# Global attention: row scores two banks wide, column scores one bank wide, value products copied out by ScalarE

### What is the reference?

```python
B, S, D, H = (2, 512, 256, 16); HD = D // H      # x is (8, 1024, 256)
qkv = jnp.einsum('bsd,ed->bse', x, qkv_w) + qkv_b
q, k, v = ...                                    # each (b, H, s, HD)
scores = jnp.einsum('bhqe,bhke->bhqk', q, k) * scale
attn = jax.nn.softmax(scores, axis=-1)
out = jnp.einsum('bhqk,bhke->bhqe', attn, v)
```

### What was edited?

Per turn, the four row matmuls become two pairs, each pair filling a two-bank buffer of 1024 keys, and one `tensor_reduce` per pair writes the negated maximum directly. The four column matmuls each fill a one-bank buffer, and four exponentials of one head (512 columns) replace two of two heads. TensorE's order within a turn changes from column 0, column 1, row, row, column 2, column 3, row, values, row to column 0, column 1, row pair, column 2, values of the turn before, column 3, row pair. Two copies of the value products per iteration move from VectorE to ScalarE. The split of the maxima takes five small VectorE operations instead of six. PSUM use stays at eight banks.

```diff
-        row_ps = [st.ps(f"row_ps{i}", [P, CH]) for i in range(2)]
-        col_ps = [st.ps(f"col_ps{i}", [P, 2, CH]) for i in range(2)]
+        row_ps = [st.ps(f"row_ps{i}", [P, 2, CH]) for i in range(2)]
+        col_ps = [st.ps(f"col_ps{i}", [P, CH]) for i in range(2)]
...
                 pe.wait_ge(maxed, t * UNITS + u + 1)
-                pe.matmul(row_ps[u % 2][:], q1[p][0:ROWS, h, qt * P:(qt + 1) * P],
-                          k1[p][0:ROWS, h, half * CH:(half + 1) * CH], start=True, stop=True).then_inc(row_mm, 1)
+                for half in range(2):
+                    mm = pe.matmul(row_ps[u % 2][:, half], q1[p][0:ROWS, h, qt * P:(qt + 1) * P],
+                                   k1[p][0:ROWS, h, half * CH:(half + 1) * CH], start=True, stop=True)
+                mm.then_inc(row_mm, 1)
...
+                pe.wait_ge(exped, t * EXPS + 4 * m + h + 1)
+                pe.matmul(col_ps[h % 2][:], k2[p][0:K2, h, kt * P:(kt + 1) * P],
+                          q2[p][0:K2, h, qc * CH:(qc + 1) * CH], start=True, stop=True).then_inc(col_mm, 1)
...
-                for s in range(STEPS):
-                    for j in range(2):
-                        col_scores(t, k, p, s, j)
-                    for j in range(2):
-                        ahead = unit(t, k, p, 2 * s + j)
-                        if ahead:
-                            row_scores(*ahead)
-                        if j == 0:
-                            v_step(t, k, p, s)
+                for m in range(TURNS):
+                    col_scores(t, k, p, m, 0)
+                    col_scores(t, k, p, m, 1)
+                    ahead = unit(t, k, p, 2 * m)
+                    if ahead:
+                        row_scores(*ahead)
+                    col_scores(t, k, p, m, 2)
+                    v_step(t, k, p, m)
+                    col_scores(t, k, p, m, 3)
+                    ahead = unit(t, k, p, 2 * m + 1)
+                    if ahead:
+                        row_scores(*ahead)
...
+            def copy_o(t, qc):
+                act.wait_ge(v_mm, t * TURNS + (qc + 1) * KT + V_CREDIT)
+                act.wait_ge(turned, t * 2 + qc + 1)
+                act.copy(o_sb[qc][:], o_ps[:]).then_inc(o_read, 1)
...
+                act.activation(probs[m % 4][:, h], col_ps[h % 2][:], ACT.Exp,
                                scale=float(EA) ** -0.5).then_inc(exped, 1)
...
-                ve.tensor_reduce(half_max[:, u // 2, u % 2:u % 2 + 1], row_ps[u % 2][:], AXX, ALU.max
-                                 ).then_inc(maxed, 1)
+                ve.tensor_reduce(neg_max[p][:, u:u + 1], row_ps[u % 2][:].rearrange("r a n -> r (a n)"), AXX, ALU.max,
+                                 negate=True).then_inc(maxed, 1)
```

More of the change, by code:

```diff
@@ L236, in attn_core @@
 def attn_core(nc, parts, values, ident, heads_out):
-    UNITS = 4 * KT * 2
-    STEPS = 2 * KT * 2
-    TURNS = STEPS // 2
+    UNITS = 4 * KT
+    TURNS = 2 * KT
+    EXPS = 4 * TURNS
     HALF = UNITS // 2
-    TURN_SHIFT_AT = 20
-    COPY_AT = (2, 18)
-    TURN_AT = (3, 22)
+    TURN_SHIFT_AT = 11
+    COPY_AT = (1, 9)
+    TURN_AT = (2, 12)
     V_CREDIT = 2 * TURNS + 4
@@ L262, in attn_core @@
         probs = [st.sb(f"probs{i}", [P, 4, CH]) for i in range(4)]
-        half_max = st.sb("half_max", [P, 4 * KT, 2])
-        neg_max = st.sb("neg_max", [P, 4 * KT])
+        neg_max = [st.sb(f"neg_max{i}", [P, 4 * KT]) for i in range(2)]
         left = st.sb("left", [P, 4 * KT])
+        least = st.sb("least", [P, 4 * KT])
         shift = st.sb("shift", [P, SHIFT_ROWS, 4 * KT], BF16)
@@ L368, in row_scores @@
             def row_scores(t, k, p, u):
-                h, qt, half = u // (2 * KT), u // 2 % KT, u % 2
+                h, qt = u // KT, u % KT
                 if u == 0:
@@ L372, in row_scores @@
                 pe.wait_ge(maxed, t * UNITS + u + 1)
-                pe.matmul(row_ps[u % 2][:], q1[p][0:ROWS, h, qt * P:(qt + 1) * P],
-                          k1[p][0:ROWS, h, half * CH:(half + 1) * CH], start=True, stop=True).then_inc(row_mm, 1)
+                for half in range(2):
+                    mm = pe.matmul(row_ps[u % 2][:, half], q1[p][0:ROWS, h, qt * P:(qt + 1) * P],
+                                   k1[p][0:ROWS, h, half * CH:(half + 1) * CH], start=True, stop=True)
+                mm.then_inc(row_mm, 1)
             def turn_shift(t, k, p):
-                pe.wait_ge(dve, t * 6 + 6)
+                pe.wait_ge(dve, t * 5 + 5)
                 if not (isinstance(t, int) and t == 0):
@@ L380, in turn_shift, with col_scores @@
                 pe.transpose(misc_bf, shift[:].rearrange("r j x -> r (j x)"), idb[:]).then_inc(shift_mm, 1)
-            def col_scores(t, k, p, s, j):
-                qc, kt, pair = s // (2 * KT), s // 2 % KT, s % 2
-                if s == 0 and j == 0:
+            def col_scores(t, k, p, m, h):
+                qc, kt = m // KT, m % KT
+                if m == 0 and h == 0:
                     pe.wait_ge(in2[p], k * 208 + 208)
                     pe.wait_ge(shift_in[p], k * 48 + 48)
-                if j == 0:
[L388 to L393, removed]
+                pe.wait_ge(exped, t * EXPS + 4 * m + h + 1)
+                pe.matmul(col_ps[h % 2][:], k2[p][0:K2, h, kt * P:(kt + 1) * P],
+                          q2[p][0:K2, h, qc * CH:(qc + 1) * CH], start=True, stop=True).then_inc(col_mm, 1)
             def times_v(t, k, p, m):
@@ L398, in times_v @@
                     pe.wait_ge(o_read, t * 2 + qc + 1)
-                pe.wait_ge(exped, t * STEPS + 2 * m + 4)
+                pe.wait_ge(exped, t * EXPS + 4 * m + 6)
                 for h in range(4):
@@ L403, in times_v, with v_step @@
                 mm.then_inc(v_mm, 1)
[L405 to L411, removed]
+            def v_step(t, k, p, m):
+                if m > 0:
+                    times_v(t, k, p, m - 1)
                 elif not (isinstance(t, int) and t == 0):
-                    times_v(t - 1, k + p - 1, 1 - p, TURNS + m)
+                    times_v(t - 1, k + p - 1, 1 - p, TURNS - 1)
             def turn_back(t, qc):
@@ L426, in body @@
                 last = isinstance(t, int) and t == NI - 1
-                for s in range(STEPS):
-                    for j in range(2):
-                        col_scores(t, k, p, s, j)
-                    for j in range(2):
-                        ahead = unit(t, k, p, 2 * s + j)
-                        if ahead:
-                            row_scores(*ahead)
-                        if j == 0:
-                            v_step(t, k, p, s)
-                    if s == TURN_AT[0] and not first:
+                for m in range(TURNS):
[10 more added lines that the diff above has]
+                        row_scores(*ahead)
+                    if m == TURN_AT[0] and not first:
                         turn_back(t - 1, 1)
-                    if s == TURN_AT[1]:
+                    if m == TURN_AT[1]:
                         turn_back(t, 0)
-                    if s == TURN_SHIFT_AT and not last:
+                    if m == TURN_SHIFT_AT and not last:
                         turn_shift(t + 1, k + p, 1 - p)
@@ L454, in _ @@
             act.sem_inc(exped, 2)
+            act.sem_inc(o_read, 1)
             def copy_shift(t, k, p):
@@ L460, in copy_shift, with exp @@
                 act.copy(shift_t[p][:], misc_bf).then_inc(shift_ev, 1)
[L462 to L465, removed]
+            def copy_o(t, qc):
+                act.wait_ge(v_mm, t * TURNS + (qc + 1) * KT + V_CREDIT)
+                act.wait_ge(turned, t * 2 + qc + 1)
+                act.copy(o_sb[qc][:], o_ps[:]).then_inc(o_read, 1)
+            def exp(t, k, p, m, h):
+                act.wait_ge(col_mm, t * EXPS + 4 * m + h + 1)
+                if h == 0:
+                    act.wait_ge(v_mm, t * TURNS + m - 3 + V_CREDIT)
+                act.activation(probs[m % 4][:, h], col_ps[h % 2][:], ACT.Exp,
                                scale=float(EA) ** -0.5).then_inc(exped, 1)
             def body(t, k, p):
+                first = isinstance(t, int) and t == 0
                 last = isinstance(t, int) and t == NI - 1
-                for s in range(STEPS):
-                    exp(t, k, p, s)
-                    if s == TURN_SHIFT_AT and not last:
+                for m in range(TURNS):
+                    if m == COPY_AT[0] and not first:
+                        copy_o(t - 1, 1)
+                    if m == COPY_AT[1]:
+                        copy_o(t, 0)
+                    for h in range(4):
+                        exp(t, k, p, m, h)
+                    if m == TURN_SHIFT_AT and not last:
                         copy_shift(t + 1, k + p, 1 - p)
@@ L476, in _ @@
             pipelined(act, NI, [(body, 1)], peel=2)
+            copy_o(NI - 1, 1)
         @blk.gpsimd
@@ L487, in _, with row_max, split_max @@
             ve.sem_inc(normed, 2)
-            ve.sem_inc(o_read, 1)
             ve.wait_ge(const_in, 16)
```

(38 more changed lines are left out.)

### Where does the old version spend its time?

The page is one execution under the profiler, slowest core; times in us unless marked ns, Lnnn a source line. Parts: engine busy times, 40 slices in busy tenths (PEclk is TensorE's granted clock), DMA queues, the critical chain, the costliest instruction groups (busy, mean ns, idle before and its releaser), DMA issues. The chain is left out here.

```text
span 6561.4 us, 122940 instructions
## 1 busy us (share of the span) xinstructions
PE 5891.5 (90%) x34188; PEld 3326.0 (51%) x34188; DVE 4172.5 (64%) x11072; ACT 2923.3 (45%) x5749; POOL 1781.8 (27%) x1746
## 2 busy tenths in 40 slices
PE   8799999999996799999899799999899898888677
PEld 4222222222224466666555466666555465666566
DVE  6788888888774566666222466666333333888787
ACT  2166666666562466666111366666211122222266
POOL 2100000000003566666111266666311100222154
PEclk9799999999998899999899899999899998999888
DMA  7644444444435100100211101001212155232332
GB/s 234 134 73 73 73 73 73 73 75 75 72 61 148 54 29 28 31 29 27 69 51 42 40 30 30 28 29 31 75 61 64 42 184 186 79 83 83 89 97 81
DMA packets 571634, 477.35 MB, mean 73 GB/s; under 512 B 128029, under 2 KB 498513, under 8 KB 569425
## 3 DMA queue, kind: packets, MB, share of 16 engines
q1 hardware_dynamic: 571472, 475.68, 30.5%
HBM read 315.22 MB, written 159.48 MB: 72 GB/s over the span
## 5 line engine op out<-in xcount | busy, mean ns | idle before, releaser
L496 DVE TENSOR_REDUCE co_half_max<-co_row_ps 128x1 f32<-128x512 f32 x2048 | 1319.5, 687 | 322.5 <-PE co_row_ps L373 284.8
L465 ACT ACTIVATE co_probs<-co_col_ps 128x1024 f32<-128x1024 f32 x1024 | 1042.9, 1024 | 670.6 <-PE co_col_ps L390 643.6
L373 PE MATMUL co_row_ps<-co_k,co_q 96*128 96x512 bf16 x2048 | 811.4, 400 | 138.8 <-DVE co_half_max L496 52.4
L373 PEld LDWEIGHTS co_row_ps<-co_k,co_q 96*128 96x128 bf16 x2048 | 197.3, 96 | 1053.1 <-DVE co_half_max L496 937.8
L1066 POOL TENSOR_TENSOR wa_probs<-wa_probs,wa_recip 128x512 f32<-128x512 f32 x512 | 522.2, 1041 | 465.2 <-DVE wa_recip L1107 465.2
L1095 DVE CUSTOM_DVE_ANT_0 wa_sim<-wa_s_ps,wa_mask 128x256 f32<-128x256 f32 x1024 | 375.8, 414 | 402.1 <-PE wa_s_ps L926 383.0
L390 PE MATMUL co_col_ps<-co_q,co_k 99*128 99x512 bf16 x2048 | 619.2, 384 | 0.6
L987 ACT ACTIVATE wa_probs<-wa_sim,wa_low 128x256 f32<-128x256 f32 x1024 | 511.2, 502 | 193.5 <-DVE wa_low L1095 193.5
L401 PE MATMUL co_o_ps<-co_probs,co_v 128*32 128x512 f32 x4096 | 549.9, 609 | 11.6 <-DVE co_o_sb L522 11.1
L1340 ACT ACTIVATE gf_ge<-gf_g_ps,gf_bias 128x512 f32<-128x512 f32 x192 | 131.8, 687 | 824.5 <-PE gf_g_ps L1314 824.5
L679 POOL MEMSET cl_zero<- 8x256 f32 x1 | 0.3, 302 | 1778.4 <-POOLq L37 1778.4
(11 more groups left out here) (218 smaller groups left out, 9932.9 us busy)
## 6 DMA issues: line engine op xcount, KB each, us to landing
co_q<-qk_parts SPq DMA_DIRECT2D x384, 128.0 KB, 4.3
co_k<-qk_parts SPq DMA_DIRECT2D x384, 128.0 KB, 6.9
qk_parts<-pj_split SPq DMA_DIRECT2D x96, 256.0 KB, 2.8
rec<-tp_recs SPq DMA_DIRECT2D x16, 1028.0 KB, 6.8
ts_rc<-rec SPq DMA_DIRECT2D x64, 257.0 KB, 2.7
values<-pj_v SPq DMA_DIRECT2D x64, 256.0 KB, 3.6
co_v<-values SPq DMA_DIRECT2D x32, 512.0 KB, 9.1
wa_xr<-x SPq DMA_DIRECT2D x128, 128.0 KB, 2.0
```

The source lines that it names most:

```text
L373: pe.matmul(row_ps[u % 2][:], q1[p][0:ROWS, h, qt * P:(qt + 1) * P], k1[p][0:ROWS, h, half * CH:(half + 1) * CH], start=True, stop=True).t ...
L465: act.activation(probs[s // 2 % 4][:, 2 * (s % 2):2 * (s % 2) + 2], col_ps[s % 2][:], ACT.Exp, scale=float(EA) ** -0.5).then_inc(exped, 1)
L496: ve.tensor_reduce(half_max[:, u // 2, u % 2:u % 2 + 1], row_ps[u % 2][:], AXX, ALU.max).then_inc(maxed, 1)
```

### What were the times without the change?

| what | value |
|---|---|
| median of 3 runs | 6564.87 us (6560.09 to 6565.91) |
| the profiled execution's own time / its span | 6563.55 us / 6561.4 us |
| granted TensorE clock, mean of the span | 0.958 |
| from 400 to 1600 us (attention core): PE / DVE / ACT busy | 1112.4 / 969.1 / 727.7 us of 1200 |
| granted clock in those three stretches of 400 us | 0.99, 0.99, 0.98 |
| exponentials of two heads that ran in those 1200 us | 711, two per turn |
| idle before the row matmuls' weight loads there, ended by a maximum | 644.9 us |
| idle before the exponentials there, ended by a column matmul | 451.3 us |

### What was expected?

TensorE, with two loops of waiting round it, was taken to bound the core. Gains of 25 (steady turns), 32 (splits, normalizations) and 6 us (opening), less 18 (copies), summed to 45 to 50: 6518 us, range 6440 to 6572.

### Did it help?

Slower: a run takes 0.82% more time than it did.

The changed kernel takes 6616.42 us (6614.21 to 6625.03) beside 6565.01 us for the kernel before: a ratio of 1.0082, 95% interval 1.0065 to 1.0100, or 51 us slower.

The account below looks back on a forecast made before the run.

Parts of the forecast that it names:

- Steady turns: Attention core: a turn of 3.14 us falls to 3.08 to 3.10, gaining 0.05 x 512, about 25 us.
- the release: Attention core: handing column 0's buffer back for column 2 after its exponential costs about 0.12 us.
- VectorE off the path: Attention core: two wider maxima cost less than four at 0.687 us and the copy leaves VectorE, so it has slack.
- Splits, normalizations, copies and the opening: Core turns with splits and normalizations gain 32 us, copies on ScalarE give back 18, the opening bounded by maxima gains 6.
- The loop's edge: Attention core's loop: named among what lifts a mean turn to 3.38 us from a steady 3.14; no gain or loss forecast.
- The rival named: Core turns: exponentials of nearly 0.7 us and hand-overs 0.05 dearer add 0.15 x 512, giving 6593 us; slower had chance 0.15.

### Why was the prediction wrong?

The main cause of the 51 us is an engine's jump back to the start of its loop that falls into a burst of loads. The engine has to fetch instructions through DMA engines that are full of data, and stands still until they are free: 7.91 us at each of 13 jumps, where the jump that set the pace before cost 2.92. It goes on 1.31 to 1.33 us after the last instruction packet has ended, at all 13, and that packet starts only about when the loads end. Two experiments show it from both sides. With the load order changed so that no load was under way at the jump, ScalarE's program being the same, the stop fell to 2.44 us. With the kernel before given only the later place of its transposes back, which moves the loads onto VectorE's jump, that stop grew from 2.92 to 6.75 us and the kernel lost 74 us. With ScalarE's loop written out, the changed kernel took 6466.0 us, 150 less, of which 35 are shorter turns and the rest the jumps.

**The sum.** The longer stops are 13 x (7.91 less 2.92), 65 us. Beyond its stop each jump costs 1 to 2 us more: 1.0 by the run without ScalarE's loop, 1.4 by the run with half its jumps (6548.9 us), 1.8 by the kernel before with later transposes. That is 13 to 26 us; that it is TensorE at the lower clock after the stop fits the trace but is only argued. Together 78 to 91 us were lost. Measured were 51, so the rest of the change gained some 27 to 40 us; that number is a difference and was not measured alone.

**Steady turns, right but for size.** The prediction gave 3.08 to 3.10 us for a turn, from a column's wait for the exponential two before it; 3.127 was measured, 0.02 under before, not 0.05. The exponential took 0.597 us where 0.60 was estimated. From column 0 to column 2 the forecast had 1.22 and the trace has 1.15 (1021.01 to 1022.16): no run shows the 0.12 put down for the release, the column follows its exponential by 0.05. From column 2 to the value products it had 0.22, and the trace has 0.32 (1022.16 to 1022.48). Part of the length goes with ScalarE's loop: with it written out four exponentials in a row took 2.33 us instead of 2.41, and a turn 3.049.

**VectorE off the path, right.** Between 400 and 1600 us no wait of TensorE in the list ends on a maximum any more, where it was 645 us before. Splits, normalizations, copies and the opening, put at 20 us gained net, weren't measured one by one; with 10 us from the turns, 17 to 30 are left for them by the sum above.

**The loop's edge, the step that failed.** The prediction named "the loop's edge" among what makes the mean turn (3.38 us) longer than a steady one (3.14) and gave it no term in the sum: it was carried over unchanged. It changed in three ways. ScalarE's body grew from 200 to 308 instructions, which alone takes its jump from 0.24 to nearly 3 us (2.92 in the kernel before with 108 instructions added that nobody waits for, 2.44 with idle DMA engines). VectorE's shrank from 314 to 174, and its jump became cheap, 0.31. And the transposes back moved by 1.5 turns, which put the loads 6.0 us ahead of the jump instead of 12.1, across it, and that made the stop 7.91. The lengths of the loops, VectorE's stop and the place of the loads could be read before the run; that loads across a jump add 5 us could not. Without the collision the exchange of one dear jump for another would have been even and, by the sum above, the change a gain of some 27 to 40 us beside the 45 to 50 forecast. The kernel that would show it, the changed one with its transposes back in turn 11, was not run.

**The rival named, wrong too.** Slower was to come from exponentials of nearly 0.7 us and dearer hand-overs in every turn, 0.15 us more a turn. The exponential took 0.597 and a turn came out 0.03 to 0.05 over the forecast, still shorter than before: the loss sat in 13 places, not in 512 turns.

**Why a jump needs instructions at all.** The Trainium skill, "Runtime: NRT & Kernel Launch", section "Instruction fetch mechanics", says that a taken branch whose target isn't in the window held on chip forces a DMA fetch before execution goes on. The trace agrees: an 8 KB instruction packet follows each dear jump, and the engine goes on 1.0 to 1.6 us after it has ended. The section gives 512 instructions for most engines, refilled in blocks of 256, the next one fetched while the current one runs. Bodies of 308 and 314 fit into 512 and are longer than one block; they stop for 2.4 to 2.9 us, so fitting into the whole window isn't enough here. It gives TensorE 2048, and TensorE's body of 750, or 1280 with its matmuls, does jump in 0.27 us.

### What carries over to other kernels?

A loop's jump back is an event with a place in time: see in the trace which engine stops there, count the instructions of each engine's body before and after a change, and look at what the DMA engines do at that moment. Moving a store or a transpose by a turn can cost more than the work that was optimized, because it moves the loads behind it. Where the engine that sets the pace has a long body, write its loop out or take more iterations in a trip: that brought 150 and 67 us here. Where ScalarE had slack and a cheap jump it brought nothing.

### What did the runs show of the hardware?

- A jump back took 0.24 us with a body of 200 instructions on ScalarE, 0.31 with 174 on VectorE and 0.27 with 750 on TensorE (1280 with its matmuls), but 2.44 with 308 on ScalarE with idle DMA engines, 2.92 with loads ending about a microsecond after the jump, and 2.92 with 314 on VectorE; with 614 it was no dearer than with 308 (7.54 and 7.91, both among loads). Where between 200 and 308 the step lies wasn't tried.
- Instruction packets of 8 KB began 0.9 to 1.1 us after the jump with idle DMA engines and up to 6.5 us after it with full ones. The engine went on a fixed time after the last had ended: 1.31 to 1.33 us on ScalarE in the changed kernel, 1.6 on VectorE with the transposes moved.
- Four exponentials of 512 columns took 2.41 us in ScalarE's loop, with register instructions between them, and 2.33 us with the loop written out. The cause of the 0.08 wasn't tried alone.
- After a stop of 7.9 us TensorE's granted clock stayed at half, 1.2 GHz, for 10.8 us on average (13 spells, 139.9 us in all), and after VectorE's 2.9 us in the kernel before for 4.1 (10 spells at 13 jumps, 41.0 us).
